# The last tile of each expert is weighed and added with 112 rows in place of 103

## The diff under test

GpSimd weighs and adds the last tile with its 103 rows rounded up to the next multiple of 16, 112. The nine rows more of `ye` are cleared once, ahead of the stage. Their fields are zero too, so their weight is zero, and their address is the spare row of their slot (615 to 623). VectorE still writes 103 rows.

```diff
+    def rows_added(t):
+
+        return -(-rows_of(t) // 16) * 16
+
...
+        rest_cleared = sem("rest_cleared")
...
             def body(e, par, more):
 
                 for t in range(TILES):
-                    m = rows_of(t)
+                    m = rows_added(t)
                     pool.wait_ge(y_kept, stage_value(e, TILES, t + 1))
...
             nc.vector.memset(xe[:, :, FULL, C:C + FIELDS], 0.0).then_inc(fields_cleared, 1)
+            nc.vector.memset(ye[:, :, FULL, :], 0.0).then_inc(rest_cleared, 1)
+            dve.wait_ge(rest_cleared, 1)
```

## The computation

```python
E, K, CF, D, F = 32, 2, 1.2, 256, 1024
C = int(math.ceil(T * K / E * CF))          # 615 rows for each expert
...
xe = jnp.zeros((E, C, D), x.dtype).at[flat_e, pos_d].add(x_rep, mode='drop')
he = jax.nn.gelu(jnp.einsum('ecd,edf->ecf', xe, w1) + b1[:, None, :], approximate=False)
ye = jnp.einsum('ecf,efd->ecd', he, w2) + b2[:, None, :]
y_flat = ye[flat_e, jnp.minimum(pos, C - 1)] * valid[:, None].astype(x.dtype)
y = (y_flat.reshape(T, K, D) * w[..., None]).sum(axis=1)
...
x = _layernorm(x + ffn(x))
```

## Where the time went without the edit

| | us |
|---|---|
| time, median of three runs | 2626.47 |
| span of the profiled execution | 2630.3 |
| TensorE matmuls busy | 1993.7 (76%) |
| VectorE busy | 1948.7 (74%) |
| GpSimd busy | 1340.5 (51%) |
| ScalarE busy | 980.0 (37%) |
| idle time of TensorE ahead of `down` (L1249), until VectorE's `ye` | 47.0 |
| VectorE's waits at L1362 for the adds to `sums`, 21 times | 93.0 |
| GpSimd's waits at L1314 for the adds to `sums`, 31 times | 347.2 |

### Its profile

How to read it: one execution, slowest core, us unless ns; L and a number is a source line. 1 busy time by engine, 2 the same in 40 slices (tenths; PEclk the granted TensorE clock), 3 DMA queues, 4 the chain that set the end, 5 groups by cost and what they waited for, 6 DMA issues and landing times. The chain is left out here.

```text
span 2630.3 us, 34985 instructions
## 1 busy us (share of the span) xinstructions
PE 1993.7 (76%) x11174; PEld 1441.2 (55%) x11174; DVE 1948.7 (74%) x3235; ACT 980.0 (37%) x1663; POOL 1340.5 (51%) x762
## 2 busy tenths in 40 slices
PE   5646777777677777776765389999999999999930
PEld 2213333333233333333332289999998989999930
DVE  4959999999999999999999256566555556555514
ACT  2113323333233233332232154555444444444415
POOL 3625656656655666666665325554444445445440
PEclk9878988898889888988886589999999999999975
DMA  3941112201110111111110145454444445444427
GB/s 90 230 98 54 27 34 56 57 24 48 40 55 24 46 37 54 32 37 36 43 54 15 35 128 115 123 128 108 102 114 100 106 107 117 107 109 111 97 22 257
DMA packets 221672, 209.08 MB, mean 79 GB/s; under 512 B 61916, under 2 KB 201312, under 8 KB 221600
## 3 DMA queue, kind: packets, MB, share of 16 engines
q1 hardware_dynamic: 133200, 164.29, 22.4%
q0 software_dynamic: 77824, 34.89, 8.5%
q10 hardware_dynamic: 10576, 9.13, 1.0%
HBM read 118.65 MB, written 75.24 MB: 74 GB/s over the span
## 5 line engine op out<-in xcount | busy, mean ns | idle before, releaser
L1040 POOL TENSOR_TENSOR prod<-S,rT 128x2048 f32<-128x2048 f32 x128 | 537.9, 4203 | 311.5 <-DVE S L820 310.3
L820 DVE TENSOR_TENSOR_SCAN S<-wT,S,vb 128x512 f32<-128x512 f32 x512 | 624.9, 1262 | 0.0
L1314 POOL DMA_INDIRECT sums<-ye,sum_at x160 | 352.6, 2204 | 517.0 <-DMA sums<-ye,sum_at 347.2
L1249 PE MATMUL down<-w_parts,h_parts 128*128 128x256 f32 (+1 forms) x3840 | 484.8, 288 | 47.3 <-DVE ye L1394 47.0
L1249 PEld LDWEIGHTS down<-w_parts,h_parts 128*128 128x128 f32 (+1 forms) x3840 | 476.2, 190 | 53.0 <-DVE ye L1394 50.1
L1233 PE MATMUL up<-x_parts,w_parts 128*128 128x308 f32 x3072 | 464.7, 308 | 1.5 <-DVE x_parts L1342 1.5
L1233 PEld LDWEIGHTS up<-x_parts,w_parts 128*128 128x128 f32 x3072 | 440.0, 189 | 2.0 <-issue 1.8
L563 PE MATMUL vb<-v_stack,pick_v 128*128 128x512 f32 x512 | 217.1, 510 | 257.5 <-DVE S L820 218.9
L1284 ACT ACTIVATE h_full<-up,b_now 128x616 f32<-128x616 f32 x256 | 198.4, 775 | 495.3 <-PE up L1233 435.2
L1385 DVE TENSOR_TENSOR h_parts<-h_full,h_parts 128x616 fp32r<-128x616 f32 x256 | 210.3, 822 | 207.5 <-ACT h_parts L1284 197.5
L813 DVE TENSOR_TENSOR vb<-vb,kT 128x512 f32<-128x512 f32 x512 | 327.8, 685 | 33.6 <-PE vb L563 32.8
(11 more groups left out here) (168 smaller groups left out, 2505.7 us busy)
## 6 DMA issues: line engine op xcount, KB each, us to landing
w_raw<-in_L_ffn_w_dram SPq DMA_DIRECT2D x64, 1024.0 KB
expert_in_rows<-y_tok SPq DMA_DIRECT2D x10, 1957.5 KB, 28.0
xe<-expert_in_rows SPq DMA_DIRECT2D x32, 522.0 KB
v_stack<-v_parts SPq DMA_DIRECT2D x64, 256.0 KB, 4.5
x_tok<-in_L_attn_x_dram SPq DMA_DIRECT2D x16, 512.0 KB
x_res<-in_L_attn_x_dram SPq DMA_DIRECT2D x16, 512.0 KB, 3.5
sums<-x_row SPq DMA_DIRECT2D x16, 512.0 KB, 2.9
rows<-sums SPq DMA_DIRECT2D x16, 512.0 KB, 6.0
```

What stands on the lines that cost most here:

```text
L820: dve.tensor_tensor_scan(line[:, 1:TC + 1], wT[:, par, half, :], vb[:, p % 2, g, :], line[:, 0:1], ALU.mult, ALU.add).then_inc(scanned, 1)
L1040: pool.tensor_tensor(prod[:, q % 2], S[:, q % RING, :, 0:TC], rT[:, par, half, None, :].to_broadcast([P, QUAD, TC]), ALU.mult).then_inc(pr ...
L1249: last = pe.matmul(down[0:m, (par * TILES + t) % 2, 0:C], h_parts[:, hp, f, t * P:t * P + m], w2_parts[:, par, wp, f, :], start=(f, n) == ...
L1314: pool.indirect_dma_start(out=sums[:, :], out_offset=bass.IndirectOffsetOnAxis(ap=sum_at[0:m, par, t:t + 1], axis=0), in_=ye[0:m, par, t, ...
```

## Timing with the edit

Faster: a run takes 3.8% less time than it did.

The changed kernel took 2525.15 us (median of four runs, 2523.37 to 2527.71) against 2625.67 us for the kernel before (2623.08 to 2628.91): a ratio of 0.9615, 95% interval 0.9586 to 0.9644. The profiled executions had spans of 2526.0 and 2630.3 us.

A forecast was written before the change was run, and what follows sets the result against it. The prediction took TensorE as nearly always busy in the experts' stage, stopped by slow adds. Its 31 steps times 2.9 us gave 90 us, nearly all of it taken: 2538 us, range 2515 to 2582 us.

The forecast's parts named there:

- It goes as one thin stream: An expert's last add, 103 rows: the chip's transfers ran at 11 to 13 GB/s for about 12 us.
- 112 rows are spread like the 128 are: The last add with 112 rows, sixteen times seven: spread like the 128-row adds, issued in about 1.7 us.
- land within a few: The 112 rows of the last add land within a few us, so neither VectorE nor TensorE waits for them.
- VectorE waits for the landing and TensorE for VectorE: At an expert's last add: VectorE waited 7.78 us for the rows; TensorE, whose banks VectorE empties, stood 5.53 us.
- Nine more rows and one clear: Added work: nine more 1 KB rows in each add, none on the path, and one clear ahead, under 1 us.
- 31 steps times 2.9 us: Steps from expert to expert, 32.1 us each: if every one becomes like the good 29.20 us step, 90 us.
- 47 of it idle time: Part of the 90 us in the experts' stage: 47 us of idle time that the profile page names.
- the rest is clock that is lost after the stops: The 90 us beyond the 47 us idle: granted clock 0.93 in a step after a stop, 1.00 in a good one.
- If the clock stays where it is: Case in which the granted clock does not recover: only the 47 us of idle time come off, 2579 us.

## Afterwards

### Why the prediction was right, and where its sum was off

**The cause.** The gain of 100.5 us (2625.67 to 2525.15) is the end of a serial transfer. Added with 103 rows, a prime number, the last tile of each expert went to DRAM one row after another: the rows took 9.9 us (median), and the add had landed 15.5 to 20.9 us after its issue began. With 112 rows they go sixteen at a time and take 1.7 us, and the add lands after about 7. With 109 rows, again a prime number, and all else as in the changed kernel, the time was 2643.52 us, 1.0062 times that of before; with 104 rows it was 2523.23 us. What the number of packets shows in each of these kernels is one rule: the rows go in rounds of the largest divisor of their number that isn't over 16, and each round makes 16 packets, of which those that carry no row have 8 bytes. That gives 1648 packets for 103 rows (one at a time), 1744 for 109, 848 for 106 (two), 592 for 111 (three), 128 for 104 (thirteen) and 112 for 112 (sixteen), and the totals of the queue fit all six.

The Trainium skill, "DMA: Bandwidth & Descriptors", section "Why a DMA increments its semaphore by 16 and not by 1", states how the divisor is found: the number of transfer engines is the largest one up to 16 that divides the sizes of the slowest dimension on both sides, with an exception for some direct copies issued from GpSimd. The packet counts of this case agree with that and show no such exception for these indirect adds, at 103, 104, 106, 109, 111 and 112 rows.

**"It goes as one thin stream; 112 rows are spread like the 128 are."** Right. The prediction read it from 11 to 13 GB/s for about 12 us; the share of busy transfer engines in the wait, 0.06, and the packets say the same, though the rows themselves took 9.9 us. The issue was forecast at 1.7 us and took 1.50; "land within a few" was rather more, 7.4 us for the last add of all (2463.66 to 2471.05).

**"VectorE waits for the landing and TensorE for VectorE."** Right. VectorE's 93.0 us of waits for the adds and TensorE's 47.0 us for VectorE are both gone. GpSimd's issue had also been longer, 4.1 us in place of 1.5. But the first row came only 0.6 us later for it (5.3 us after the start of the issue in place of 4.7), where the rows going one after another cost 8.2 us (9.9 in place of 1.7; medians over the experts). For the last add of all the first row came 3.1 us later (5.1 in place of 2.1). With quick landings GpSimd's own time costs nothing: a kernel that gave it 3.42 us of other work for each expert had a stage of TensorE of 913.4 us against 913.2.

**"Nine more rows and one clear cost next to nothing."** Right: with 104 rows, one more than needed, the ratio to before was 0.9603 (0.9562 to 0.9643), with 112 it was 0.9615 (0.9586 to 0.9644). The clear itself took 0.49 us, ahead of the stage.

**The sum: 31 steps times 2.9 us is 90 us, 47 of it idle time and "the rest is clock that is lost after the stops".** The total was near, 90 against 100.5 us, and the split was wrong. Clock gave back 20.7 us, not 43. The prediction measured the steps by GpSimd's adds, from 1550.0 to 2558.7 us, and took them for TensorE's. TensorE's own stage, from its first to its last `down` matmul, was 981.0 us long and became 913.2, a gain of only 67.8 us. The other 39.5 us had piled up between the engines: GpSimd's steps were about 32.1 us, TensorE's about 31 (981.0 us for 32 experts), so GpSimd fell behind until it was one whole expert late, and at the end TensorE was done while 50.8 us of adds remained. Now it is 11.3. The last add's own quicker landing, about 9.5 us of this (7.4 us from the start of its issue to the norm in place of 16.9), was in no term of the sum at all, as the steps were counted only up to its issue; that makes most of the 13 us by which the time came out under the forecast of 2538 us.

**"If the clock stays where it is, only the 47 us come off, 2579 us."** This bound was wrong for the same reason: without any change of the clock the 39.5 us behind the last matmul would still have come off, and the time would have been near 2546 us (an estimate: the measured 2525.15 us and the 20.7 us that the clock gave back).

**What the prediction lacked is the threshold.** In these kernels a slow landing cost nothing until the chain of an expert's adds was longer than the 29.1 us that TensorE needs for an expert. The chain runs from the first issue to the last (13 to 21 us, with the weighing between) and through the last landing. With 103 rows it was 29.1 us at best, 37.3 at worst and 32.1 on average. A kernel in which only every second expert was added with 103 rows had the same 16.3 us landings, and TensorE's stage in it took 913.4 us: the quick expert between let GpSimd catch up. Had each slow add its own price, 52 us would have come back; the time was 2531.69 us, 6.5 above that of the changed kernel. With 106 rows and landings of about 11 us the stage was 913.4 us too.

**What stays open.** With 103 rows the issue of the last add was held 6.1 to 7.2 us in eight of the experts, with nothing named that held it (86.0 us in 33 times for all adds). Those eight steps were 34.6 to 37.3 us long, the others 31.0 on average, so the chain was too long without the holds too, but they are a part of its price. With 112 rows such waits are 12.0 us in 4 times, with 104 rows 6.9 in 4, with 111 rows 53.3 in 37, with 106 rows 55.9 in 37 and with 109 rows 122.6 in 37. So they grow with the number of packets, but no run here isolates what holds the issue. The kernel with 111 rows ran at 0.9664 of before, slightly above its kin, with a stage of TensorE that was no longer.

### What to carry to other kernels

Give a transfer that is shared out by rows a number of rows with a large divisor up to 16, and beware of primes: one spare row (104 for 103) was worth 100 us here. The runs show this for indirect adds issued by GpSimd; no other kind was tried. Look for it in the profile as a queue with far more packets than rows, a transfer share of one sixteenth, and GpSimd waiting on its own adds. And when a side chain holds the main engine, compare the lengths of the two chains for one step, and look for the backlog behind the main engine's last instruction: it is a term of its own, and a side chain that is shortened below the main engine's step has nothing more to give.

### What the runs showed of the hardware that was not expected

- Rows are shared out by divisors of their number, up to 16, and not by rounding: 104 rows go thirteen at a time, 111 three, 106 two, 103 and 109 one.
- A round with fewer rows than 16 still makes 16 packets: 103 rows left 1545 packets of 8 bytes beside 103 of 1 KB, and the issue took GpSimd 4.1 to 4.8 us where 112 rows took 1.5 to 1.7.
- The rows of one add took 9.9 us one at a time (103 rows), 5.0 two at a time (106), 3.7 three at a time (111) and 1.7 to 1.8 thirteen or sixteen at a time (104, 112).
- After 5.5 us without a matmul TensorE was granted 0.50 of its clock for the first 2.6 us, and 1.00 again within 9.6 us; through 913 us without a stop it kept 1.00.
